# Reordering the state-space stage around its half boundaries, and a capacity search in nine steps with part of the counts as signs on ScalarE

### What does this kernel compute?

```python
# state-space block
delta = softplus(dt + dt_proj_b);  A = -exp(A_log)
dA  = exp(einsum('bld,dn->lbdn', delta, A))
dBu = einsum('bld,bln,bld->lbdn', delta, B, u)
state = dA[t] * state + dBu[t];  y[t] = einsum('bdn,bn->bd', state, C[t])
y = (y + u * D) * silu(z);  return y @ out_proj_w.T

# experts, threshold router: of the tokens that chose an expert, only the first
# `capacity` by R = p - rank (ties by token order) are kept
tok_order = argsort(-R, axis=0)
keep[tok_order[:capacity], e] = True
scores = where(assign_mask & keep, probs, 0)
h = gelu(einsum('nd,efd->enf', x, w1));  y = einsum('ne,end->nd', scores, einsum('enf,edf->end', h, w2))
```

### What does the change do?

In the state-space stage: the decays of the first two units go to PSUM like all others (the banks are swapped, and the last two projections of the time step take other banks); the gate multiplication of a half comes after the scan of the next half's second unit instead of its first, and TensorE's start sums and out-projection move with it; VectorE scans ahead at the start and after the batch boundary; the load of the next stage's weights is issued after all rows; GpSimd's last read-out is that of unit 61 (it was 62); the last scan and read-out are cut in two.

In the search: nine steps for ten. The first and the last count eight candidates exactly on VectorE; the seven in between count four on VectorE and three as sums of signs on ScalarE, whose offset TensorE adds. ScalarE does its hidden units between the steps. The tail has one wait on TensorE fewer.

```diff
-    SUM_BANK, DECAY_BANKS, C_BANK = 6, (4, 0), 2
+    SUM_BANK, DECAY_BANKS, C_BANK = 6, (0, 4), 2
-    decay = lambda m: first_decays[:, m, :] if m < 2 else decay_banks[m % 2]
+    decay = lambda m: decay_banks[m % 2]
-    by_pool = lambda m: m % NSTATE % 3 == 2
+    LAST_POOL = UNITS - 3
+    by_pool = lambda m: m % NSTATE % 3 == 2 if m < LAST_POOL else m == LAST_POOL
-    PAIR = dict(zip(LEAD, [0, 1, 2, 3, 0, 2, 1, 3, 2, 0, 3, 1, 2, 0]))
+    PAIR = dict(zip(LEAD, [0, 1, 2, 3, 0, 2, 1, 3, 2, 0, 3, 1, 3, 1]))
# SyncE
                 if m == B_SLOTS:
-                    load(sp)
                     store_rows(1)
+                if m == 2:
+                    sp.wait_ge(s_b[0], 16)
...
+            load(sp)
# TensorE
-            pe.wait_ge(s_gate, 4)
+            pe.wait_ge(s_z, 1)
             time_step(1, 0)
-            pe.wait_ge(s_dt, 1)
             time_step(1, 1)
-
-            pe.wait_ge(s_z, 1)
-            pe.wait_ge(s_skip, NC_)
-            start_sums(0)
-            pe.wait_ge(s_proj, GB * ALL_BATCH)
+            pe.wait_ge(s_zl, NC_)
             for m in range(UNITS):
                 if not by_pool(m):
                     spread(m)
+                if m == 0:
+                    pe.wait_ge(s_skip, NC_)
+                    start_sums(0)
+                if n == 1 and k:
+                    start_sums(NC_ * b + k)
                 if n == 1 and b and k == 0:
-                    project_out(b - 1, 1, c.bank(SUM_BANK + 1))
+                    for g in range(GB):
+                        project_out(b - 1, g, c.bank(SUM_BANK + g))
+                    continue
+                if n == 2 and b and k == 0:
+                    continue
+                if n == 3 and b and k == 0:
                     pe.wait_ge(s_add, GB * b)
                     start_sums(NC_ * b)
+                    total(m - 3)
+                    total(m - 2)
+                    continue
...
-            total_pool(UNITS - 2)
-            total(UNITS - 1)
-            pe.wait_ge(s_st, UNITS)
+            total_pool(LAST_POOL)
+            total_last()
# VectorE
-            for m in range(UNITS):
-                scan(m)
-                if n == 0 and m:
+            for m in range(UNITS - 1):
+                scanned = scan_up_to(m)
+                if m == 0:
+                    scanned = scan_up_to(DEPTH - 1)
+                if n == 1 and m > 1:
                     gates(NC_ * b + k - 1)
-                if n == 1 and b and k == 0:
-                    add_out(b - 1, 0, c.bank(SUM_BANK))
+                if n == 2 and b and k == 0:
+                    for g in range(GB):
+                        add_out(b - 1, g, c.bank(SUM_BANK + g))
+                if n == 3 and b and k == 0:
+                    scanned = scan_up_to(m + 1)
                 if not by_pool(m):
                     read_out(m)
...
-            gates(HALVES - 1)
+            last_scan(0)
+            last_read_out(0)
+            last_scan(1)
+            last_read_out(1)
+            dve.wait_ge(s_sump, pool_before(UNITS))
+            dve.wait_ge(s_gate, HALVES)
+            for g in range(GB):
+                dve.wait_ge(s_sum, dve_before(LAST) + g + 1)
+                gate_part(HALVES - 1, g)
# router, TensorE
+                nc.tensor.matmul(total_of(k), c.same_expert, offsets[:, 0:WAYS], start=True, stop=False, skip_group_check=True)
+                pe.wait_ge(s_cnt, k + 1)
+                pe.wait_ge(s_sign, k)
+                nc.tensor.matmul(total_of(k), c.same_expert, counts[:, 0:WAYS], start=False, stop=True, skip_group_check=True).then_inc(s_tot, 1)
             meanwhile(k)
# router, ScalarE
+        for k in range(STEPS):
+            if not exact(k):
+                act.wait_ge(s_cand, k + 1)
+                for i in range(ON_VECTOR, WAYS):
+                    ins = nc.scalar.activation(hits[:, i - 1, :], key_t, ACT.Sign, scale=-1.0, bias=cands[:, i:i + 1], accum_out=counts[:, i:i + 1])
+                ins.then_inc(s_sign, 1)
+            meanwhile(k)
# router, VectorE
-            cl.link(nc.vector.scalar_tensor_tensor(out=cands, in0=c.const["ways"], scalar=step, in1=best.to_broadcast([P, WAYS]),
-                                                   op0=ALU.mult, op1=ALU.add))
-            cl.mark(ts(step, step, 1.0 / WAYS, None, ALU.mult))
-            for i in range(1, WAYS):
+            nc.vector.scalar_tensor_tensor(out=cands[:, 0:n], in0=c.const["ways"][:, 0:n], scalar=float(WAYS) ** -k, in1=best.to_broadcast([P, n]),
+                                           op0=ALU.mult, op1=ALU.add).then_inc(s_cand, 1)
+            for i in range(1, n if exact(k) else ON_VECTOR):
```

More of the change, by code:

```diff
@@ L305, in mamba_stage @@
     UNITS = HALVES * NSTATE
-    SUM_BANK, DECAY_BANKS, C_BANK = 6, (4, 0), 2
+    SUM_BANK, DECAY_BANKS, C_BANK = 6, (0, 4), 2
     B_SLOTS, C_SLOTS, DEPTH, LATE = 3, 2, 3, 3
+    LAST = UNITS - 1
     free = [x[:, i:i + NC_ * SEQ] for x, start in zip(c.regions, c.mamba_free) for i in range(start, x.shape[1] - NC_ * SEQ + 1, NC_ * SEQ)]
@@ L314, in mamba_stage @@
     inp, state = cv.take(DEPTH, SEQ), cv.take(DEPTH, SEQ)
-    first_decays = cv.take(2, SEQ)
     spare = [flat(x)[:, i * SEQ:(i + 1) * SEQ] for x in (c.a, c.nb) for i in range(2)]
@@ L428, in start_sums, with total_last @@
                     nc.tensor.matmul(c.bank(SUM_BANK + g), skip_d[:, k, :], u[b][:, k, g * GRP:(g + 1) * GRP], start=True, stop=False)
+            def total_last():
+                for g in range(GB):
+                    pe.wait_ge(s_rd, dve_before(LAST) + g + 1)
+                    nc.tensor.matmul(c.bank(SUM_BANK + g), c.ident, read[:, dve_before(LAST) % 2, g * GRP:(g + 1) * GRP],
+                                     start=False, stop=True).then_inc(s_sum, 1)
             def total(m):
@@ L688, in read_out, with last_scan, last_read_out, gate_part @@
                 nc.vector.tensor_tensor(read[:, r % 2, :], state[:, m % DEPTH, :], c_all, ALU.mult).then_inc(s_rd, 1)
+            def last_scan(g):
+                part = slice(g * GRP, (g + 1) * GRP)
+                if g:
+                    dve.wait_ge(s_st, UNITS + g - 1)
+                else:
+                    dve.wait_ge(s_dec, UNITS)
+                    dve.wait_ge(s_inp, UNITS)
+                before = state[:, LAST % DEPTH, g * GRP - 1:g * GRP] if g else 0.0
+                nc.vector.tensor_tensor_scan(state[:, LAST % DEPTH, part], decay(LAST)[:, part], inp[:, LAST % DEPTH, part], before,
+                                             ALU.mult, ALU.add).then_inc(s_st, 1)
+            def last_read_out(g):
+                r, part = dve_before(LAST), slice(g * GRP, (g + 1) * GRP)
+                dve.wait_ge(s_st, UNITS + g)
+                if g == 0:
+                    dve.wait_ge(s_c, r + 1)
+                    dve.wait_ge(s_sum, r - 1)
+                nc.vector.tensor_tensor(read[:, r % 2, part], state[:, LAST % DEPTH, part], c_all[:, part], ALU.mult).then_inc(s_rd, 1)
+            def gate_part(half, g):
+                b, k = divmod(half, NC_)
+                part = slice(g * GRP, (g + 1) * GRP)
+                nc.vector.tensor_tensor(gate[b][:, k, part], c.bank(SUM_BANK + g), gate[b][:, k, part], ALU.mult).then_inc(s_y, 1)
             def gates(half):
-                b, k = divmod(half, NC_)
                 dve.wait_ge(s_sum, dve_before(NSTATE * (half + 1)))
@@ L695, in gates @@
                 for g in range(GB):
-                    part = slice(g * GRP, (g + 1) * GRP)
-                    nc.vector.tensor_tensor(gate[b][:, k, part], c.bank(SUM_BANK + g), gate[b][:, k, part], ALU.mult).then_inc(s_y, 1)
+                    gate_part(half, g)
             for b in range(ALL_BATCH):
@@ L709, in _, with scan_up_to @@
             evacuate_proj()
-            for m in range(UNITS):
+            scanned = 0
+            def scan_up_to(m):
+                for x in range(scanned, m + 1):
+                    scan(x)
+                return max(scanned, m + 1)
+            for m in range(UNITS - 1):
                 b, k, n = where(m)
-                scan(m)
-                if n == 0 and m:
+                scanned = scan_up_to(m)
+                if m == 0:
+                    scanned = scan_up_to(DEPTH - 1)
+                if n == 1 and m > 1:
                     gates(NC_ * b + k - 1)
-                if n == 1 and b and k == 0:
-                    add_out(b - 1, 0, c.bank(SUM_BANK))
+                if n == 2 and b and k == 0:
[3 more added lines that the diff above has]
+                    scanned = scan_up_to(m + 1)
                 if not by_pool(m):
                     read_out(m)
-                if n == 1 and b and k == 0:
-                    add_out(b - 1, 1, c.bank(SUM_BANK + 1))
                 if m == 4:
@@ L2099, in _ @@
             squares(NTB - 1)
-ROUTER_NAMES = ("router shifted logits exp_in exp_out key_ready key_turned count total keep_ready keep_turned expert_weights_ready")
```

(102 more changed lines are left out.)

6 lines of the change are left out of this document (1 added, 5 removed).

### What did one profiled run look like?

How to read it: one execution, slowest core, us unless ns; L and a number is a source line. 1 busy time by engine, 2 the same in 40 slices (tenths; PEclk the granted TensorE clock), 3 DMA queues, 4 the chain that set the end, 5 groups by cost and what they waited for, 6 DMA issues and landing times. The chain is left out here.

```text
span 1214.5 us, 15083 instructions; the slowest of 8 cores (1203.8 to 1214.5 us)
## 1 busy us (share of the span) xinstructions
PE 974.4 (80%) x5154; PEld 484.9 (40%) x5154; DVE 753.6 (62%) x1698; ACT 495.5 (41%) x737; POOL 332.8 (27%) x216
## 2 busy tenths in 40 slices
PE   2977777775767879788848999799984899978868
PEld 1322232223426444445512333366662344433337
DVE  3888888996675543616658894522235988436724
ACT  2763233231313443433322777533332366641453
POOL 0279897993003522510260000100014000030000
PEclk9878999998658989988976999999996999996878
DMA  3455575761301000001253100000015210002000
GB/s 85 121 174 198 174 224 155 238 194 64 128 0 38 1 1 0 1 1 50 90 163 84 58 14 2 9 1 1 2 34 197 60 50 6 2 2 53 2 1 5
DMA packets 26539, 81.43 MB, mean 67 GB/s; under 512 B 5705, under 2 KB 11337, under 8 KB 25625
## 3 DMA queue, kind: packets, MB, share of 16 engines
q1 hardware_dynamic: 25937, 80.15, 21.1%
q10 hardware_dynamic: 528, 0.34, 0.1%
HBM read 74.58 MB, written 3.93 MB: 65 GB/s over the span
## 5 line engine op out<-in xcount | busy, mean ns | idle before, releaser
L1523 DVE TENSOR_REDUCE small<-psum 128x1 f32<-128x512 f32 (+3 forms) x304 | 184.7, 656 | 40.0 <-PE psum L1411 24.2
L680 DVE TENSOR_TENSOR_SCAN scratch<-psum,scratch 128x1024 f32<-128x1024 f32 x62 | 140.4, 2280 | 2.2 <-POOL scratch L604 1.7
L559 ACT ACTIVATE psum<-weights,small 128x1024 f32<-128x1024 f32 x62 | 69.3, 1118 | 137.3 <-DVE scratch L680 137.3
L1479 ACT ACTIVATE scratch<-psum 128x1024 f32<-128x1024 f32 (+1 forms) x96 | 88.3, 954 | 81.6 <-PE psum L1436 55.0
L2454 DVE SCALAR_TENSOR_TENSOR x_stream<-psum,expert_weights,x_stream 128x128 f32<-128x128 f32 x168 | 47.3, 344 | 101.1 <-PE psum L2342 95.7
L2342 PEld LDWEIGHTS psum<-weights,scratch 128*128 128x128 f32 x832 | 100.8, 196 | 18.2 <-issue 14.2
L433 PE MATMUL psum<-products,constants 128*128 128x512 f32 x176 | 97.8, 689 | 12.3 <-DVE products L688 12.2
L2342 PE MATMUL psum<-weights,scratch 128*128 128x128 f32 x832 | 102.9, 280 | 1.1 <-DVE x_stream L2454 0.6
L2388 ACT ACTIVATE scratch<-psum,weights 128x512 f32<-128x512 f32 x80 | 55.0, 687 | 88.2 <-PE psum L2324 88.2
L1411 PE MATMUL psum<-weights 125*128 125x512 bf16 (+3 forms) x192 | 59.0, 378 | 33.5 <-DMA weights<-q_parts 32.3
L2324 PE MATMUL psum<-scratch,weights 128*128 128x512 f32 (+1 forms) x192 | 77.2, 552 | 4.1 <-ACTq L2374 2.4
(11 more groups left out here) (387 smaller groups left out, 1770.6 us busy)
## 6 DMA issues: line engine op xcount, KB each, us to landing
normed<-bc_rows SPq DMA_DIRECT2D x43, 512.0 KB, 5.4
normed_again<-bc_rows SPq DMA_DIRECT2D x31, 512.0 KB, 6.0
normed_t<-bc_rows SPq DMA_DIRECT2D x10, 512.0 KB, 7.0
weights<-in_retention SPq DMA_DIRECT2D x1, 5066.5 KB, 17.2
weights<-in_wide_experts SPq DMA_DIRECT2D x1, 4193.0 KB, 15.8
weights<-in_gated_layer SPq DMA_DIRECT2D x1, 3868.5 KB, 13.2
weights<-k_parts SPq DMA_DIRECT2D x24, 96.0 KB
weights<-q_parts SPq DMA_DIRECT2D x24, 96.0 KB
```

Source lines behind the costliest of these rows:

```text
L559: nc.scalar.activation(decay(m), delta[b][:, k, :], ACT.Exp, scale=neg_a[:, k, n:n + 1]).then_inc(s_dec, 1)
L680: nc.vector.tensor_tensor_scan(state[:, m % DEPTH, :], decay(m), inp[:, m % DEPTH, :], 0.0, ALU.mult, ALU.add).then_inc(s_st, 1)
L1479: nc.scalar.activation(room_of(n, t)[:, 2 * pair:2 * pair + 2, 0:w], c.psum[:, first:first + 2, 0:w], ACT.Exp, scale=SCORE_SCALE).then_inc ...
L1523: nc.vector.tensor_reduce(dst, scores, AX.X, ALU.max, negate=True).then_inc(s_max, 1)
```

### How fast was the old version?

| what | before |
|---|---|
| time, median of 3 runs | 1225.75 us (1223.92 to 1280.55) |
| profiled execution: time | 1216.34 us |
| span of its slowest core (7) | 1214.5 us |
| granted clock, mean of core 7 | 0.896 |
| PE busy in the span | 974.4 us (80%) |
| DVE busy | 753.6 us (62%) |
| ACT busy | 495.5 us (41%) |
| POOL busy | 332.8 us (27%) |
| scans on VectorE (L680), with decays in PSUM | 62, mean 2.28 us |
| read-outs on VectorE (L688) | 44, mean 1.22 us |

### What did the forecast say?

The prediction took VectorE to set the end in the state-space stage, GpSimd close behind, and in the search. Stage 15 us plus search 7.4 us made 22.4 us off 1225.75: 1203.4, predicted as 1204 us, range 1194 to 1213.

### Did it help?

The edit saved 0.96% of the run time.

The changed kernel took 1212.49 us (median of 4 runs, 1210.29 to 1230.79) against 1225.54 us: ratio 0.9904, 95% interval 0.9875 to 0.9932. A second measurement, six runs beside 17 of the kernel before, gave a median of 1204.16 us against 1225.24 us: ratio 0.9866, 0.9823 to 0.9909. The two intervals overlap, and together they say that the change takes off about 1 to 1.5%.

The account below looks back on a forecast made before the run.

Parts of the forecast that it names:

- The waits for the sums at the half boundaries go: State-space stage: VectorE's four waits for the sums, 15.1 us, 5.9 of it at the stage's end, would largely go.
- GpSimd takes only a little back: State-space stage: GpSimd, near its own limit, would take back a little of the 8 us gained at the half boundaries.
- The start gives 3 us: Stage start: two more scans fill the first read-out's 6.20 us wait for the spread of C; taken as 3 us.
- the end 4 us: Stage end: GpSimd's late read-out goes, VectorE makes one read-out (1.22 us) more, the last scan is halved; 4 us.
- the boundaries between 8: Half boundaries before the stage's end: some 8 of 9.2 us of VectorE's waits for the sums would go.
- The sum of 15 us: State-space stage: the total gain forecast from its start, half boundaries and end, 15 us.
- Moving the weight load only clears the queue: Load of the next stage's weights: issued later, it still lands before that stage asks; no time gain was counted.
- ScalarE's three signs bound a middle step of the search, at 2.95 us: Seven middle search steps: three signs take perhaps 1.6 us against 1.87 for seven counts; a step about 2.95 us, before 3.36.
- search, preparation and tail together: Capacity search: steps fall from 33.6 to 27.7 us, shorter preparation and tail give 1.5 more; 7.4 us in all.
- The strongest way to the other side: Search: Sign/Gelu table loads make middle steps about 4.8 us; if the stage also gains nothing, about 1236 us; no separate chance.
- The time: 15 us and 7.4 us taken off the time before: Whole kernel: stage gain 15 us plus search gain 7.4 us, 22.4 us off 1225.75 us, giving 1203.4 us.

### Why was the prediction partly right and partly wrong?

The prediction was 1204 us; the first measurement gave 1212.49 us, the second 1204.16 us. The main cause of the measured outcome: the search gives 9.6 us on every core (router and experts 89.0 to 79.4 us), and the reordered state-space stage gives 7.9 us on average where 15 were forecast, because the rows of B and C that DMAs spread from HBM now arrive late on some cores. In the profiled executions the stage took, by core, 236.7 to 244.0 us before and 224.6 to 241.2 us with the change, so its slowest core gained 2.8 us. With 79 of the 84 row transfers left out it took 224.8 us on the cores that kept their clock, 6.4 us less than the 231.2 us with them: nearly all of what is missing to the forecast.

On top of this the first measurement paid for the clock, for which the forecast had no term. In each of its four runs one or two pairs of cores had been granted a lower clock for a stretch; in the three below 1214 us these pairs ended at 1208 to 1210 us, where the others stood at 1181 to 1195 us, and so set the time. In the four runs of the second measurement that had no such pair the time was 1200.49 to 1204.9 us.

- *The waits for the sums at the half boundaries go, GpSimd takes only a little back.* The first half held: 15.1 us of VectorE's waits became 1.9 us. Over the eight cores they were 13.2 to 18.5 us before and 1.3 to 5.2 us after. The second is the step that failed. GpSimd's waits for rows during the stage, which were 0.0 to 6.2 us a core (mean 2.7) before, became 7.5 to 25.0 us (mean 12.3), and VectorE's waits for GpSimd went from 2.9 to 7.2 us on average; new waits of VectorE for ScalarE, 1.2 to 4.6 us a core, stand beside them. Row waits and stage go together by core: 7.5 and 8.9 us with 225.1 and 224.6 us, 20.8 and 25.0 us with 237.5 and 241.2 us. With the transfers left out, VectorE's waits for GpSimd were 1.6 to 4.5 us. The forecast looked at GpSimd's busy time as its limit and not at what feeds it. Why the rows come late is in part argued: the same 84 transfers of 512 KB stand in less time, and VectorE's pauses, in which the slots could fill up, are gone. Why some cores' packets are slow and others' not (DMA engines busy 79% of the time for 194 GB/s on the worst core, 64% for 191 GB/s on a good one, 62% for 195 GB/s on a core before) stays open.

- *The start gives 3 us, the end 4 us, the boundaries between 8.* The sum of 15 us for a core whose rows come in time was about right: 239.1 - 224.8 = 14.3 us without the transfers, and with them, in the run of the reordered stage alone, four cores took 223.6 to 226.2 us. The start gave 3.7 us: from the first scan to the end of three scans and two read-outs it took 15.8 us before and 12.2 us after, means of the eight cores. (On single cores it is up to 6 us, where TensorE was also granted more clock: the products of the time step took 5.96 us at a granted clock of 0.61 on core 7 before and 3.67 us at 1.00 on core 4 after.) At the end a count was off. The forecast charged one read-out more to VectorE, but it makes 44 in both kernels: it takes over that of unit 62 and gives up that of unit 61. From the end of unit 61's scan to the next norm, with two scans and two read-outs in it, every core before took 18.7 or 18.8 us; with the transfers left out five cores took 15.5 us, and the changed kernel in its second measurement 16.3 to 19.2 us. That is 3.2 us at best and 0.8 us on average, where 4 were forecast. For a core whose rows come in time this leaves some 7 us for the boundaries.

- *Moving the weight load only clears the queue.* With the load put back early the stage lasted 228.3 to 234.9 us on cores that kept the clock, inside the changed kernel's spread of 224.6 to 241.2 us: no effect seen, and one of 2 us would not show.

- *ScalarE's three signs bound a middle step of the search, at 2.95 us.* They did, but a size was off. Three signs with their sums took 1.26 us where 1.6 were taken, since reading a sum (0.19 us) overlaps the next activation, and steps lasted 2.40 to 2.61 us. From the first candidates to the experts' weights the search took 28.0 us against 37.7 us, means of the eight cores: 9.7 us, where 7.4 were forecast for search, preparation and tail together. ScalarE's activations stood 0.39 us apart (321.27 - 320.88). The Trainium skill, page "ScalarE: Activation LUTs", section "Rules for kernel authors", budgets about 0.3 us plus 0.83 ns per element for one whose bias is read from a column, which is 0.41 us for 128 elements (an estimate from that page); this case's trace agrees.

- *The strongest way to the other side: Sign and Gelu need different function tables, so that every middle step pays two table loads.* It did not come. No load stands between Sign and Gelu in the search; the next activation starts 0.04 us after the last sum is read. The Trainium skill, same page, section "Table sets: the hidden batching unit", says that cheap functions (relu, copy, identity, abs) lie in every set as filler; that Sign can stand beside Gelu without a load is what this trace shows.

- *The time: 15 us and 7.4 us taken off the time before.* The forecast added what one core gains and took it from the slowest core's time. By the median over pairs of cores the gain in the second measurement was 1213.9 - 1190.8 = 23 us; the traces account for 17.5 us of it (9.6 + 7.9), and most of the rest is that the traced execution before was a quick one, whose pairs ended at a median of 1209.1 us. The slowest core gained less: between runs in which every pair kept its clock the time went from 1221.8 us (median of 12) to 1202.5 us (median of 4), 19.3 us. So it is in part luck that the second measurement fell on the number forecast: the stage gave 7 us less than its term, the search 2 us more, and the median before beside it (1225.24 us) has runs with a lost clock in it, without which it is 1221.8 us.

- *No term for the clock.* What parts 1212 from 1204 us is how many pairs lost it: 6 of 16 in the first measurement, 3 of 24 in the second. Whether the change brings this about stays open. On the chip of the second measurement it did not: 3 of 24 pairs lost it with the change, 8 of 68 before. On the other chip the reordered stage alone lost it on 19 of 40 pairs, the kernel before on 13 of 76.

### What carries over to other kernels?

When a change removes the pauses of the engine at the limit, look at what those pauses let catch up: here GpSimd's busy time said that it had room, and the DMAs that feed it had none on some cores. Read such a stage on every core before and after, for a gain that half of the cores have moves a time little that is the slowest core's. Count the executions in which a pair lost its clock for each kernel, too, and on more than one chip, before a difference of 1% is put down to the edit. An experiment that takes the transfers away altogether (here the first rows stay in place and all units use them) shows in one run what the stage costs when it never waits for them.

### What did the runs show of the hardware?

A pair of cores can be granted a lower clock for about 160 us while the other pairs, that of its own die too, keep theirs. In the profiled execution after, cores 2 and 3 lost it twice. Windows of core 2 around the first stretch (from and to in us, length; busy us and count of PE, PEld, DVE, ACT and POOL; granted clock, DMA share, GB/s):

```profile
508.00:519.00 11.00, 8.94 (x32) 3.79 (x31) 4.48 (x26) 6.09 (x10) 2.35 (x1) 1.00 0.00 1
521.00:545.00 24.00, 21.60 (x66) 9.91 (x66) 6.25 (x31) 7.38 (x13) 0.81 (x1) 0.81 0.17 62
661.00:677.00 16.00, 15.91 (x80) 5.07 (x83) 12.50 (x24) 10.16 (x12) 0.00 (x0) 0.81 0.18 52
680.00:700.00 20.00, 19.43 (x137) 7.66 (x140) 18.05 (x38) 15.30 (x20) 0.40 (x1) 1.00 0.26 60
```

All twelve such stretches in the traces of this case, in four executions, last 158 to 161 us, with the usual short falls to half speed between, and both cores of the pair enter and leave together. Core 2, then core 4, in the second one:

```profile
960.00:1000.00 40.00, 39.30 (x258) 16.86 (x260) 29.24 (x59) 22.46 (x28) 0.40 (x1) 0.80 0.22 52
```

```profile
960.00:1000.00 40.00, 38.66 (x313) 17.62 (x315) 33.27 (x68) 25.98 (x34) 0.40 (x1) 1.00 0.13 32
```

TensorE was busy alike on both, at a mean granted clock of 0.80 against 1.00 (2.4 GHz), and core 2 got through 258 matmuls where core 4 did 313. A loss cost 12 to 18 us: from the third norm to the end cores 2 and 3 took 854.1 and 855.6 us, cores 0, 1, 4 and 5 820.3 to 825.2 us, and cores 6 and 7, with one loss, 835.8 and 840.8 us.

The rows' transfers slow down unevenly over the cores although each moves the same bytes: the median from issue to landing of the ten rows that go to one of the two slots of C was 6.5 us on core 5 and 9.0 us on core 3 of one execution (of the second measurement; below the row of core 3: transfers, KB of each, median us), and 7.0 us on core 7 before. For the 74 other rows the medians were 5.7 and 5.8 us on core 5, 6.3 and 6.8 us on core 3, and 5.4 and 6.0 us on core 7 before:

```profile
normed_t<-bc_rows SPq DMA_DIRECT2D x10, 512.0 KB, 9.0
```
